# An attention kernel on one core: in units of four key blocks the first product with v goes ahead of the fourth group of transposes

**Trace summary.** One profiled execution on the slowest core, in us unless ns is written; L12 is line 12 of the kernel. 1 busy time (PEld: TensorE's weight loads), 2 busy tenths in 40 slices (PEclk: granted clock), 3 DMA queues, 4 the chain that ended last, 5 costly groups with the idle time before them and its releaser, 6 DMA issues.

```text
span 2348.3 us, 33501 instructions
## 1 busy us (share of the span) xinstructions
PE 2312.7 (98%) x11776; PEld 1958.1 (83%) x11776; DVE 1485.8 (63%) x3630; ACT 1133.4 (48%) x2220; POOL 953.1 (41%) x803
## 2 busy tenths in 40 slices
PE   8999999998999999999999999999999999999998
PEld 6888888876888888888888888888888888888877
DVE  5453444435667676767676677767666767676765
ACT  3544535254444454545454445445444545454544
POOL 3010010103545454545454454545454545454542
PEclk9999999999999999999999999999999999999999
DMA  7766767797131313031212243221313131313010
GB/s 258 267 235 217 280 218 275 266 320 278 37 108 45 108 37 111 33 117 50 104 45 99 81 162 102 97 100 45 108 46 108 37 109 36 117 42 112 28 52 21
DMA packets 107814, 288.43 MB, mean 123 GB/s; under 512 B 8832, under 2 KB 41600, under 8 KB 96640
## 3 DMA queue, kind: packets, MB, share of 16 engines
q1 hardware_dynamic: 105536, 282.10, 34.8%
q10 hardware_dynamic: 2112, 4.19, 0.5%
HBM read 202.38 MB, written 83.89 MB: 122 GB/s over the span
## 4 chain that ended last, share of the span: by engine, by line
PE 87%; DVE 4%; DMA 3%; issue 3%; ACT 2%; POOL 1%; DVEq 0%; ACTq 0%
PE ob L1170 17%; PE scores L1144 16%; PE qb L1124 14%; PE ob L1185 13%; PE ptb L1156 10%; PE ring L889 7%; PE ring L906 6%; DMA ff_raw<-in_ffw 3%; PE down L915 3%; PE ring L941 2%; DVE pT L1084 1%; ACT long_prob L1024 1%; ACT ff_w L671 1%; DVE q_sin L1079 0%; DVE q_sin L1078 0%
## 5 line engine op out<-in xcount | busy, mean ns | idle before, releaser
L1039 ACT ACTIVATE pT<-ptb 128x512 fp32r<-128x512 f32 x576 | 335.6, 594 | 460.6 <-PE ptb L1156 458.1
L1170 PE MATMUL ob<-pT,v_sb 128*128 128x512 f32 x1728 | 477.4, 403 | 0.0
L1084 DVE TENSOR_TENSOR pT<-ptb,pT 128x512 fp32r<-128x512 f32 x576 | 390.5, 688 | 93.3 <-ACT pT L1039 89.6
L1009 POOL TENSOR_TENSOR q_cos<-q_cos,q_sin 128x512 f32<-128x512 f32 x124 | 160.4, 1293 | 528.9 <-DVE q_cos L1080 528.9
L1003 POOL TENSOR_TENSOR long_prob<-long_prob,rinv 128x384 f32<-128x384 f32 (+3 forms) x256 | 304.5, 1201 | 172.0 <-DVE rinv L1102 171.9
L1124 PE MATMUL qb<-xT,wq 128*128 128x512 f32 x1488 | 366.7, 390 | 0.0
L1003 POOL TENSOR_TENSOR short_prob<-short_prob,rinv 128x512 f32<-128x512 f32 (+3 forms) x256 | 278.1, 1094 | 187.4 <-DVE rinv L1102 184.6
L1170 PEld LDWEIGHTS ob<-pT,v_sb 128*128 128x128 f32 x1728 | 306.4, 189 | 48.0 <-DVE pT L1084 0.2
L1144 PE MATMUL scores<-kT,late_qT 128*128 128x384 f32 (+3 forms) x1536 | 343.7, 359 | 0.8 <-POOL late_qT L1013 0.8
L1124 PEld LDWEIGHTS qb<-xT,wq 128*128 128x128 f32 x1488 | 278.2, 188 | 57.9
L1024 ACT ACTIVATE long_prob<-long_prob,nmax 128x384 f32<-128x384 f32 (+3 forms) x256 | 205.2, 802 | 173.1 <-DVE nmax L1061 170.6
(11 more groups left out here) (102 smaller groups left out, 2994.1 us busy)
## 6 DMA issues: line engine op xcount, KB each, us to landing
wq<-w_parts SPq DMA_DIRECT2D x126, 512.0 KB, 3.7
w_parts<-stage SPq DMA_DIRECT2D x32, 1024.0 KB, 4.9
ff_raw<-in_ffw SPq DMA_DIRECT2D x56, 384.0 KB, 3.8
k_parts<-stage SPq DMA_DIRECT2D x128, 128.0 KB, 2.4
v_parts<-stage SPq DMA_DIRECT2D x32, 512.0 KB, 3.6
w_raw<-in_wqo SPq DMA_DIRECT2D x32, 512.0 KB, 5.9
kT<-k_parts SPq DMA_DIRECT2D x32, 512.0 KB, 6.0
v_sb<-v_parts SPq DMA_DIRECT2D x16, 1024.0 KB, 8.4
```

What stands on the lines that cost most here:

```text
L1039: nc.scalar.activation(pT[:, t % 4, HI], ptb[t % 2][:], ACT.Copy).then_inc(pT_hi, 1)
L1084: nc.vector.tensor_tensor(pT[:, t % 4, LO], ptb[t % 2][:], pT[:, t % 4, HI].bitcast(F32), ALU.subtract).then_inc(pT_split, 1)
L1170: mm = nc.tensor.matmul(ob[:], v_sb[e % 2][:, x, j], pT[:, t % 4, y], start=(j == 0 and (x, y) == (HI, HI)), stop=(is_last(kind, n, j) and ...
```

**Timings so far.**

| what | before |
|---|---|
| time of the runs, median | 2351.15 us |
| time of the profiled execution | 2350.06 us |
| its span | 2348.3 us |
| PE busy | 2312.7 us (98%) |
| DVE busy | 1485.8 us (63%) |
| ACT busy | 1133.4 us (48%) |
| POOL busy | 953.1 us (41%) |
| PE share of the chain that ended last | 87% |
| granted TensorE clock | 0.999 |

**Task.**

```python
xn = layernorm(x)                                   # x: 2 x 1024 x 512, float32
q = xn @ Wq.T                                       # 32 heads of 128, rotated
k, v = from c_kv = xn @ Wdk.T, Wupk, Wupv, Wkr      # 8 key heads, each for 4 query heads
scores = einsum('bhqd,bhkd->bhqk', q, k) / sqrt(128)
attn = softmax(where(causal, scores, -1e9))
out = einsum('bhqk,bhkd->bhqd', attn, v)
return x + out @ Wo.T + (silu(xn @ Wg.T) * (xn @ Wu.T)) @ Wd.T
```

**Change tried.** In steps whose transposes belong to a unit of exactly four key blocks, `PV` of block j stands two places behind `T` of block j and no longer three. The list of tiles of such a step was T0 T1 T2 T3 PV0 PV1 PV2 PV3 and is now T0 T1 T2 PV0 T3 PV1 PV2 PV3. The places of the other products in the step are positions in this list and stay the same. `product_needs` and the waits in the program are untouched; `orders()` replays the new list.

```diff
@@ -115,11 +115,12 @@
     for k in range(units + 2):
         blocks = key_blocks(k - 1) if 1 <= k <= units else 0
         tiles = []
-        for j in range(blocks + LAG):
+        lag = LAG - 1 if blocks == AHEAD else LAG
+        for j in range(blocks + lag):
             tiles += [("T", k - 1, j)] * (j < blocks)
-            tiles += [("PV", k - 1, j - LAG)] * (LAG <= j)
+            tiles += [("PV", k - 1, j - lag)] * (lag <= j)
         tiles = tiles[:2 * blocks]
-        first_pv = min(LAG, blocks)
+        first_pv = min(lag, blocks)
```

**After the run.** The edit hardly moved the run time (-0.22%).

The kernel after the change takes 2344.27 us (median of 8 runs, 2341.83 to 2349.98); in the same session the kernel before takes 2351.07 us (8 runs). The ratio is 0.9978 with a 95% interval of 0.9968 to 0.9987, so it is faster by 0.22% (0.13% to 0.32%), 6.8 us by the medians (3.1 to 7.5 us by that interval). The profiled execution took 2345.14 us, its span is 2343.3 us and the granted clock 0.999. PE is busy for 2310.8 us, 99% of the span, and carries 89% of the chain that ended last; DVE, ACT and POOL are busy for 1484.8, 1132.9 and 953.3 us. The change adds one line to the file, so L1156 of before is L1157 here and the others move alike.

What follows compares the result with a forecast made beforehand. The prediction took TensorE to bound the kernel: 15 units at 0.52 us give 7.8 us, the first unit 0.2, so 2351.15 - 8.0 = 2343.1 us, between 2341.2 and 2346.6.

Steps and rivals of the forecast that it cites:

- TensorE bounds the stage of the units: 98% of the span, 87% of the chain: Stage of the units: TensorE is busy for 98% of the span and carries 87% of the chain that ended last.
- PV0's own needs are met, so it fills the hole: Before T3: T0's parts are long ready and ob is free from 1464.79 us, so PV0 can fill the wait.
- T3 starts after T1's low part, so no wait stays: Units of four key blocks: T3 would start at about 1466.5 us, after T1's low part ends at 1466.23.
- 0.52 us less in each of 15 units, 7.8 us in all: From T2 to the S behind PV1: 2.26 us instead of 2.78, in 15 units of four key blocks.
- The gain lasts, as TensorE has no other wait in the following units: Units behind the changed steps: S and PV move up, T3's copies stay in time, the gain lasts to the end.
- 0.2 us for the first unit: First unit of all, which waits in another manner: a gain counted as 0.2 us.
- The other engines' orders are made anew and might delay PV2 or PV3: VectorE or ScalarE reordered: PV2 or PV3 waits about 0.9 us in 16 units, near 2357 us; chance of slower 0.03.
- the 8.0 us forecast: Whole kernel: 7.8 us from 15 units and 0.2 us from the first, taken off 2351.15 us.

**Why the prediction was right, and where it was off.**

The main cause: before the change TensorE stood still in front of the fourth group of transposes (T3; T2 is the third) in each unit of four key blocks but the first, because T3 needs the PSUM bank of T1 and VectorE's low part of T1 was ready late. The first v product (PV0) was ready and stood behind T3 in TensorE's order. Put in front of T3 it covers the wait, and from the start of T2 to the scores behind PV1 it takes 2.25 us in place of 2.78. With the new order kept and only the wait put back on PV0, the kernel took 2352.27 us beside 2351.12 of the kernel before. With the old order kept and only the high and low parts of T1 and T2 made earlier on ScalarE and VectorE, it took 2343.34 us, and the eight units of a key head 110.59 to 110.67 us in place of 110.94 to 111.06. The order is the means, the wait the cause.

The Trainium skill, page "PSUM — Partial Sum Buffer", section "Engine vs sequencer instructions", says that TensorE's matmuls start and complete in program order, only weight loads may run alongside. The trace of before agrees: PV0's own needs had been met since 1464.79 us, where the sum into acc ended that frees its bank, and it started at 1466.70, behind T3:

```profile
1466.70 1.64 PE L1170 MATMUL ob<-pT,v_sb 128*128 128x512 f32 x6
```

Point by point:

- "TensorE bounds the stage of the units: 98% of the span, 87% of the chain": right, though these are shares of the whole span. In the stage itself, from 790 to 2240 us, TensorE was busy for 1446.2 of 1450 us before.
- "PV0's own needs are met, so it fills the hole": right. PV0 starts 0.35 us after T2, and no wait stands before it.
- "T3 starts after T1's low part, so no wait stays": right. The low part ends at 1463.90 us and T3 starts at 1464.20.
- "0.52 us less in each of 15 units, 7.8 us in all": right at the place (2.78 - 2.25 = 0.53 us). From the first output projection of one key head to that of the next, eight units later, 14 of the 15 intervals took 0.50 us less, 7.00 us in all (1553.55 us for the 14 before, 1546.55 after).
- "The gain lasts, as TensorE has no other wait in the following units": this is the step that failed, once. At the change of batch TensorE waited 1.10 us for the load of wo_b, one half of the output weights, in the profiled execution (SyncE issues this load behind the store of an output block, a wait of 8.04 us until it has landed, and a refill), and this interval got 0.81 us longer (111.07 to 111.88) instead of 0.50 shorter. The trace of before had shown that no margin was left there: the load landed 4.9 us after its issue at 1469.97, the products that need it started at 1474.99, and their weight load had already waited 0.20 us for it. The change takes 0.5 us out of the stretch between the store and these products, so some 0.4 us of wait follow by an estimate from the two traces even with transfers as quick as before; the rest came from a store and a load that together took 0.8 us longer in this execution. With this load issued ahead of the store, the interval took 110.57 us and the wait was gone.
- "0.2 us for the first unit": wrong by sign, though small. From T2 to the scores behind PV3 it takes 3.99 us there (581.30 to 585.29) and took 3.84 (580.24 to 584.08). T3 comes later after T2, nothing stands between PV2 and PV3 there, and PV3 now waits for T3's low part. The rows of the kernel after show it:

```profile
583.75 0.69 DVE L1085 TENSOR_TENSOR pT<-ptb,pT 128x512 fp32r<-128x512 f32 x1 [0.43 <-ACT pT L1040]
584.50 0.54 PEld L1171 LDWEIGHTS ob<-pT,v_sb 128*128 128x128 f32 x3 [0.46 <-DVE pT L1085]
```

- "The other engines' orders are made anew and might delay PV2 or PV3", the way to a slower kernel: it didn't come about, as the three orders came out the same.

The sum of the two traces: 7.00 us gained in 14 key heads, 0.81 lost at the change of batch, 0.15 lost in the first unit, and 1.06 us lost ahead of the first query projection (551.53 to 552.59 us), which the change doesn't touch; that makes 5.0 us, the difference of the spans (2348.3 and 2343.3). The start of that projection lay between 548.56 and 552.59 us in the six profiled executions, which is why a single span can't weigh a change of this size. The measured 6.8 us of the medians lie between the 6.0 us that the changed stage gained in these two traces (7.00 - 0.81 - 0.15) and the 8.0 us forecast, and their interval, 3.1 to 7.5 us, holds the 6.0 and not the 8.0. Beside the 6.0 us, the 8.0 us forecast are too large by 1.3 us at the change of batch, 0.35 us in the first unit and 0.02 us in each of the others. The line of 0.2% was passed by little: 0.22%, with 0.13% at the lower end of the interval.

For the wo_b load, the Trainium skill, page "DMA: Bandwidth & Descriptors", section "Anatomy of one DMA — SWDGE (gpsimd) path", says that any wait for a semaphore happens on the issuing sequencer, before the transfer is dispatched. The trace agrees for these transfers, which SyncE issues: it issued nothing between the store at 1459.36 us and the refill at 1467.41, though the load of wo_b behind it needed no part of either.

**What to carry to other kernels.**

When an engine runs its list in order and is busy for 98% of the span, look for each repeated short wait in it and for an instruction right behind it whose own needs are already met; the gain of one place is the difference of the distances between starts across it (2.78 us with the wait, 2.25 without), times its count, and not the 0.29 us that the wait's bracket shows. Test such a gain in both directions: put the wait back on the new order, and end the wait on the old one. Before counting on it to the end, look up the margins of the loads along the way, above all where one queue holds a store, a wait for its landing and then a load.

**What the runs showed of the hardware that was not expected.**

- Groups of four transposes and v products in turn, or all transposes first, take TensorE the same time when nothing is waited for: T2, PV0, T3, PV1 2.25 us by the starts after the change; T2, T3, PV0, PV1 would take 0.44 + 0.35 + 1.47 = 2.26 us before (0.44 is 0.79 us for the pair of groups at 1426.54 us less 0.35, and 1.47 the distance from 1466.70 to 1468.17).
- The transfer of wo_b, always 1 MB from the same place at the same point of the program, took from 4.9 to 6.3 us from issue to landing in five traces. The load moved ahead took 8.1 us, issued behind the load of v_sb.
- The stage ahead of the first query projection varied by 4.0 us between profiled executions of kernels that do the same there, more than half of what this change is worth.
- In four of the six profiled executions, those of before and after among them, the granted clock fell in the last key head, right behind a wait of TensorE of 2.62 us: to 0.50 of full speed, the lower level of 1.2 GHz, from 2283 to 2286 us before and from 2278 to 2280 us after. In the other two, the one with only the parts made earlier and the one with the load of wo_b moved, it stayed at 1.00 behind the same wait. From the end of that wait to the first product behind TensorE's next wait, the same product in both, it took 45.5 us before (2281.48 to 2326.95) and 43.9 with only the parts made earlier (2273.47 to 2317.36), so the drop costs 1.6 us, about a quarter of what this change is worth. Both traces from which the gain is read have it, so it doesn't touch their difference. Six products with wo_a behind that wait, first before, then with only the parts made earlier:

```profile
2283.53 2.76 PE L1185 MATMUL ob<-wo_a,oT 128*128 128x512 f32 x6
```

```profile
2275.19 1.55 PE L1199 MATMUL ob<-wo_a,oT 128*128 128x512 f32 x6
```
